# VectorE's operands from PSUM in a four-part graph network: one-hot numbers, attention products and exponentials

## The edit

In the second phases of "sum" and "attr" the numbers 0..124 are copied once per pass to PSUM bank 0 (free after the last eviction), and `one_hots` reads them there. "msg" keeps reading them from SBUF. In the attention the product of K and Q is written back over Q in PSUM, the product with the edge's row stays there, and the head sums read it there; the next Q into that bank therefore waits until the clamp of two groups before. ScalarE writes the spread exponentials twice: to SBUF for TensorE as before, and to PSUM banks 4 and 5 for VectorE's product with V, behind a wait for that product two groups before; the signal to VectorE comes after the second.

```diff
--- before.py
+++ after.py
@@ -827,9 +827,11 @@
                 laps(pe, TRIPS, sums)
 
             def attn(n):
-                def q_of(g, q, at_):
+                def q_of(g, q, at_, fresh=False):
 
                     pe.wait_ge(q_hot, g + 1)
+                    if not fresh:
+                        pe.wait_ge(score_ready, g - 1)
                     for k in range(PER):
                         last = pe.matmul(ps[:, 6 + q % 2, k * P:(k + 1) * P], oht_r[0:NT, q % 2, k, :],
                                          big[0:NT, ds(at_ + RE * NODES_PAD, P)], start=True, stop=True)
@@ -847,7 +849,7 @@
                     last.then_inc(attn_sums, 1)
 
                 for q, at_ in enumerate(tiles_of(PE_E, NAT_D, 0, 2)):
-                    q_of(q, q, at_)
+                    q_of(q, q, at_, True)
 
                 def lap(i, first, last):
                     at_ = tiles_of(PE_E, NAT_D, i * Q + 2, Q if not last else Q - 2)
@@ -1092,6 +1094,10 @@
                         act.wait_ge(score_ready, g + 1)
 
                         act.activation(sc_r[:, q, :, :], heads[:, q, :].unsqueeze(2)
+                                       .to_broadcast([P, PER * HEADS, DH]), ACT.Exp, scale=1.0 / DH ** 0.5)
+                        if not (first and q < 2):
+                            act.wait_ge(attn_ready, g - 1)
+                        act.activation(ps[:, 4 + q % 2, :].rearrange("p (h d) -> p h d", d=DH), heads[:, q, :].unsqueeze(2)
                                        .to_broadcast([P, PER * HEADS, DH]), ACT.Exp, scale=1.0 / DH ** 0.5)\
                            .then_inc(exp_done, 1)
                 laps(act, ATRIPS, lap)
@@ -1437,10 +1443,12 @@
                     dve.memset(T(HT, NODES_PAD, AX), 0.0)
                 ch.link(dve.memset(T(AC, NODES_PAD)[:, N:], 0.0))
 
+                numbers = iota[:, 0:NT] if way == "msg" else ps[:, 0, 0:NT]
+
                 def one_hots(g, r, fresh):
                     if not fresh:
                         dve.wait_ge(seg_done, base + g - RING + 1)
-                    dve.tensor_tensor(hots[:, r, :, :], iota[:, 0:NT].unsqueeze(1).to_broadcast([P, UNIT, NT]),
+                    dve.tensor_tensor(hots[:, r, :, :], numbers.unsqueeze(1).to_broadcast([P, UNIT, NT]),
                                       node[w][:, ds(g * UNIT, UNIT)].unsqueeze(2).to_broadcast([P, UNIT, NT]),
                                       ALU.is_equal).then_inc(onehot_ready, 1)
 
@@ -1463,6 +1471,9 @@
                 dve.wait_ge(rows_mm, base + GROUPS)
                 if w == "s":
                     dve.wait_ge(src_in, 16 * 3)
+                if way != "msg":
+                    dve.wait_ge(evicted, base + GROUPS)
+                    ch.link(dve.tensor_copy(numbers, iota[:, 0:NT]))
                 one_hots(0, 0, True)
                 one_hots(1, 1, True)
                 if way == "msg":
@@ -1504,6 +1515,9 @@
                 def quads(q):
                     return gath[:, q, :].rearrange("p (k f) -> p k f", f=D)
 
+                def q_bank(q):
+                    return ps[:, 6 + q % 2, :].rearrange("p (k f) -> p k f", f=D)
+
                 def add(g, q, at_):
                     dve.wait_ge(attn_sums, g + 1)
                     ch.wait()
@@ -1513,17 +1527,16 @@
                 def times_q(g, trip, q):
                     dve.wait_ge(kv_in[q], 16 * PER * trip)
                     dve.wait_ge(q_rows, g + 1)
-                    sch.mark(dve.tensor_tensor(quads(q), kv_r[:, q, :, 0:D],
-                                               ps[:, 6 + q % 2, :].rearrange("p (k f) -> p k f", f=D), ALU.mult))
+                    sch.mark(dve.tensor_tensor(q_bank(q), kv_r[:, q, :, 0:D], q_bank(q), ALU.mult))
 
                 def times_eh(trip, q):
                     dve.wait_ge(eh_in[q], 16 * trip)
                     sch.wait()
-                    sch.mark(dve.tensor_tensor(quads(q), quads(q), eh_r[:, q, :, :], ALU.mult))
+                    sch.mark(dve.tensor_tensor(q_bank(q), q_bank(q), eh_r[:, q, :, :], ALU.mult))
 
                 def head_sums(q):
                     sch.wait()
-                    sch.mark(dve.tensor_reduce(heads[:, q, :], gath[:, q, :].rearrange("p (h d) -> p h d", d=DH),
+                    sch.mark(dve.tensor_reduce(heads[:, q, :], ps[:, 6 + q % 2, :].rearrange("p (h d) -> p h d", d=DH),
                                                mybir.AxisListType.X, ALU.add))
 
                 def clamp(q):
@@ -1534,7 +1547,7 @@
 
                 def times_scores(g, q):
                     dve.wait_ge(exp_done, g + 1)
-                    sc = sc_r[:, q, :, :].rearrange("p (k h) d -> p k (h d)", k=PER)
+                    sc = ps[:, 4 + q % 2, :].rearrange("p (k f) -> p k f", f=D)
                     dve.tensor_tensor(quads(q), kv_r[:, q, :, D:2 * D], sc, ALU.mult).then_inc(attn_ready, 1)
 
                 def lap(i, first, last):
```

## The computation

```python
# part 0, four layers ("sum"):   agg = segment_sum(x[src], dst);  h = (1+eps)*x + agg; linear, batch norms, relu
# part 1, one layer ("attr"):    agg = segment_sum(x[dst side] @ WT + edge_attr_64 @ T, src)
# part 2, four layers ("msg"):   agg = segment_sum(relu(x[src] + ea), dst);  h = x + agg; two linears, layer norm
# part 3, attention:
score = K[src] * Q[dst] / sqrt(dh) * Eh              # 8 heads of 16
score = exp(clip(score.sum(-1, keepdims=True), -5, 5))
wV = segment_sum(V[src] * score, dst);  Z = segment_sum(score, dst)
h = x + wV / (Z + 1e-6);  batch norm;  layer norm
```

## The kernel as it stood

| what | value |
|---|---|
| time, median of 3 | 11347.94 us (11338.14 to 11354.34) |
| the profiled execution: its time, its span | 11339.58 us, 11337.8 us |
| mean granted clock of TensorE | 0.815 |
| busy over the span | PE 8202.7, DVE 6768.6, POOL 4934.6, ACT 3718.6 us |

### Its profile

How to read it: one execution, slowest core, us unless ns; L and a number is a source line. 1 busy time by engine, 2 the same in 40 slices (tenths; PEclk the granted TensorE clock), 3 DMA queues, 4 the chain that set the end, 5 groups by cost and what they waited for, 6 DMA issues and landing times.

```text
span 11337.8 us, 217788 instructions
## 1 busy us (share of the span) xinstructions
PE 8202.7 (72%) x56538; PEld 7321.7 (65%) x56539; DVE 6768.6 (60%) x15646; ACT 3718.6 (33%) x7526; POOL 4934.6 (44%) x4705
## 2 busy tenths in 40 slices
PE   4699870776977878764898977878779765656663
PEld 3466650776867768754798867768669655555553
DVE  5567750455555555565464596695885875555555
ACT  0122210402504206024401545546445343333333
POOL 0677777154171360540053062260450626565662
PEclk7555555888998999887999999999999987777776
DMA  9666669784965757952996996997979954444445
GB/s 332 186 197 196 201 168 18 266 204 132 318 176 193 256 161 264 367 188 67 286 387 239 347 335 245 341 336 251 335 255 329 332 176 130 125 128 125 128 125 69
DMA packets 1830029, 2527.05 MB, mean 223 GB/s; under 512 B 523347, under 2 KB 1053109, under 8 KB 1829497
## 3 DMA queue, kind: packets, MB, share of 16 engines
q1 hardware_dynamic: 1292060, 1275.33, 36.3%
q0 software_dynamic: 318912, 1049.17, 28.8%
q10 hardware_dynamic: 218909, 200.87, 6.4%
HBM read 1640.52 MB, written 955.49 MB: 229 GB/s over the span
## 4 chain that ended last, share of the span: by engine, by line
PE 24%; issue 12%; DVE 6%; ACT 4%; another core or an unknown queue 3%; SPq 2%; DVEq 1%; DMA 1%; ACTq 0%; POOL 0%; POOLq 0%
PE ps L803 9%; PE ps L820 9%; PE ps L823 2%; SPq L590 2%; PE ps L843 2%; PE ps L845 1%; DVE gath L1450 1%; ACT gath L1068 1%; ACT onehot L1078 1%; ACT big L1204 1%; ACT gath L1094 1%; ACT onehot L1082 0%; PE ps L834 0%; DVE gath L1522 0%
## 5 line engine op out<-in xcount | busy, mean ns | idle before, releaser
L706 POOL DMA_INDIRECT gath<-msg_units,unit_at_d x2176 | 2282.8, 1049 | 3743.2 <-DMA msg_units<-gath 2709.0
L820 PE MATMUL ps<-onehot,gath 128*128 128x125 f32 x18224 | 2613.1, 297 | 925.2 <-issue 451.6
L820 PEld LDWEIGHTS ps<-onehot,gath 128*128 128x128 f32 x18224 | 2340.4, 205 | 1189.3 <-issue 944.3
L803 PE MATMUL ps<-big,onehot 125*128 x19584 | 2272.9, 278 | 486.8 <-issue 427.7
L803 PEld LDWEIGHTS ps<-big,onehot 125*128 125x128 f32 x19584 | 2230.5, 193 | 531.8 <-issue 526.0
L1425 DVE TENSOR_SCALAR onehot<-row_b,part 125x512 f32<-125x512 uint8 x2448 | 1187.1, 486 | 1184.0 <-PE ps L803 1134.6
L1049 ACT ACTIVATE gath<-ps 128x512 f32<-128x512 f32 x2448 | 1461.5, 597 | 1298.0 <-PE ps L803 784.2
L1443 DVE TENSOR_TENSOR onehot<-iota,node_d 128x500 f32<-128x500 f32 x2176 | 1463.4, 673 | 192.0 <-issue 158.2
L716 POOL DMA_INDIRECT big<-kv_table,src_at x1088 | 1096.0, 1007 | 893.6 <-DVE gath L1538 412.0
L1457 DVE TENSOR_TENSOR big<-big,ps 128x125 f32 x2448 | 686.5, 280 | 880.0 <-PE ps L820 636.7
L678 POOL DMA_INDIRECT rec<-big,idx_ring x832 | 977.6, 1175 | 363.7 <-issue 285.8
(11 more groups left out here) (216 smaller groups left out, 9301.1 us busy)
## 6 DMA issues: line engine op xcount, KB each, us to landing
msg_units<-gath SPq DMA_DIRECT2D x2176, 256.0 KB, 4.7
big<-ea_units SPq DMA_DIRECT2D x1088, 256.0 KB
row_b<-node_row_s ACTq DMA_DIRECT2D x544, 256.0 KB
ea_units<-rec SPq DMA_DIRECT2D x16, 4352.0 KB
rec<-gath SPq DMA_DIRECT2D x272, 256.0 KB, 6.9
big<-rec SPq DMA_DIRECT2D x272, 256.0 KB
big<-in_attr_t SPq DMA_DIRECT2D x208, 256.0 KB
rec<-big SPq DMA_DIRECT2D x1, 43296.0 KB, 153.8
```

What stands on the lines that cost most here:

```text
L706: pool.indirect_dma_start(att_slot(q) if way == "attr" else gath[:, q, :], None, units, bass.IndirectOffsetOnAxis(ap=unit_at[w][:, g:g + 1 ...
L803: ins = pe.matmul(ps[:, r, c], onehot[0:NT, r, c], big[0:NT, ds(at_[q] + NA * NODES_PAD, D)], start=True, stop=True)
L820: ins = pe.matmul(ps[:, RING + r, 0:NT], x, hots[:, r, j, :], start=j == 0, stop=j == UNIT - 1)
```

## Forecast, written ahead of the run

It took GpSimd's gathers as nearest to setting the pace in "sum" and TensorE as setting it in "attr". 11348 less 85 ("sum") less 30 (attention) gave 11233 us, between 11150 and 11330; faster 0.83.

## On the chip

The edit cost 0.92% of the run time.

| kernel | median | against the kernel before, same chips |
|---|---|---|
| before | 11347.28 us (6 runs) | |
| changed | 11451.04 us (11436.32 to 11459.79, 6 runs) | 1.0092 [1.0079, 1.0105] |

The change costs 104 us. Gathers by their start times in the two traces say where: from the first to the last gather, the second phases of the four "sum" passes took 400.7, 401.6, 401.5 and 404.7 us before and 404.3, 402.4, 403.6 and 404.7 us after; "attr" 470.8 and 470.2 us; the attention 1833.1 us before and 1934.1 us after. All of the cost is in the attention, and "sum" gained nothing.

What follows compares the result with a forecast made beforehand.

Steps and rivals of the forecast that it cites:

- Gathers get shorter where VectorE reads PSUM: Second phase of "sum" and attention: gathers fall from 1.06 to about 0.95 us and from 1.01 to 0.95 us.
- 85 of the at most 120 us: Four "sum" passes: shorter gathers save 120 us at most, counted as 85 us since TensorE and VectorE sometimes delay GpSimd.
- 30 us net: Attention: shorter gathers save 65 us at most, against a mostly hidden 0.61 us exponential per group and TensorE's wait.
- The way named for the other side: Attention after each drained ring: second exponential fully on the chain, 166 us more, about 11430 us; slower given 0.10.
- TensorE's wait for the clamp is mostly hidden: Attention: this wait counts against the shorter gathers but is mostly hidden; no size of its own.
- Nothing from VectorE's own instructions: VectorE's instructions last 0.68 and 0.67 us either way, so no gain or loss was expected from them.
- The copies and the wait for the last eviction are hidden: Copies of the numbers to PSUM and that wait lie under stores GpSimd waits for anyway; no time counted.

Runs made afterwards that it cites:

- another form of ScalarE's wait: An extra one-column copy on ScalarE carries its wait for TensorE's sums; added to the kernel before (1.0005) and the changed kernel (1.0100).

## Looking back

### Why the prediction was wrong

The forecast was 11233 us, 115 us faster; measured were 11451 us, 104 us slower. Main cause: both things done to the attention cost time, and each about as much as the other: the second exponential alone 61 us (ratio 1.0055 [1.0039, 1.0072]), the products in PSUM alone 63 us (1.0051 [1.0035, 1.0068]). The gathers that the change shortens were not what the kernel waited for, so nothing came in against it. How the exponential costs its time is read from the waits; how the products cost theirs stays open. Point by point:

- *Gathers get shorter where VectorE reads PSUM: "sum" 1.06 to 0.95 us, attention 1.01 to 0.95 us.* Right: 1061 to 948 ns and 1010 to 953 ns. The Trainium skill, "VectorE: DVE Perf Modes", section "Two Vector instructions with no wait between them", says that VectorE reads its second SBUF tensor input through an interface shared with GpSimd; the traces agree, with gathers of 948 ns where no such instruction is left and 1061 ns where it was.
- *In "sum" GpSimd comes nearest to setting the pace, so 85 of the at most 120 us are gained.* The first failed step: nothing came. With the numbers in PSUM alone the kernel took 11341.19 us against 11336.54 us (1.0005 [0.9995, 1.0014]), and the 29 us that the gathers saved in one stretch came back as 29 us more of waiting for TensorE. GpSimd had waited for TensorE already, for 28 of 240 us; the forecast read that as a part of the time instead of as the sign that another loop ends last. In 380 us of one such pass TensorE waited 62 us for VectorE's one-hots and VectorE 126 us for TensorE's sums, which points to that pair; no run shortened it.
- *In the attention shorter gathers and a hidden exponential give 30 us net: exponentials are used one group later.* The second failed step. The lag of one group did not hide even the first exponential: in 500 us of the kernel before VectorE's product with V waited 63 us for it, since ScalarE came to it late, after its wait for TensorE's sums and the one-hots of a later group (one exponential began 13.2 us after the clamp that it needs). GpSimd in turn waited for that product for 106 of the 500 us. So 0.58 us put ahead of the signal counted. The exponential to PSUM first, with the signal on it, still cost 34 us (1.0026 [1.0017, 1.0036]): about half of the 61 us is the signal's delay. That the rest comes of ScalarE starting its next one-hot later is likely and not shown. The way named for the other side had the second exponential wholly on the path for 166 us; that was the right place at nearly three times the 61 us measured, a group growing by 0.22 us and not by 0.61 us. Its total of 11430 us is near the measured 11451 us by luck: it took in 85 us of gain that did not come and left out the 63 us of the products.
- *TensorE's wait for the clamp is mostly hidden.* Right: the wait alone gave 1.0000 [0.9990, 1.0010].
- *Nothing from VectorE's own instructions.* Right of their durations (the three that moved to PSUM last 687 to 692 ns, and 678 to 686 ns before, some 0.02 us a group or 6 us in all), wrong as a reason to count the products as free: the third failed step, a term of nothing that measured 63 us. With the products in PSUM alone TensorE's batches hold long steps of 2.28 us per group with no wait that the profile names, against 1.90 us before. But two kernels without the products there, with the same time per group within 0.02 us, have 1.55 and 2.00 us of them, so these steps are not shown to be the cost. Slowing GpSimd by 0.115 us per group did not bring the time back (1.0053 [1.0037, 1.0070]), nor did another form of ScalarE's wait in the whole change (1.0100 [1.0083, 1.0117], where the kernel before with that form had 1.0005). Loading the edges' rows earlier gave 1.0036 [1.0021, 1.0050], which overlaps the products' own interval. That the products in PSUM cost 63 us is measured; by what stays open.
- *The copies and the wait for the last eviction are hidden.* Right within the 5 us by which the numbers alone differ from the kernel before, which its interval does not tell from zero.

### What to carry to other kernels

An engine that is busy for 70% of a stretch and waits a little for another is not yet the one that sets the pace: look for the pair that wait for each other, and count a saving on a third engine as zero until that pair is shown to have slack. Moving VectorE's operands to PSUM does speed up GpSimd's gathers beside it, by 5 to 11% here, but pays only where the gathers end last; a copy of data made for it by another engine has its price in a loop: 61 us here ahead of the signal, 34 us behind it. An engine that works in order hides nothing behind a lag of one group while it stands in a wait for another engine first. Take a change of three parts apart before believing in its mechanism: here the part that looked safest cost as much as the one that looked risky.

### What the runs showed of the hardware

- TensorE can issue in steps of 0.7, 1.4 or 2.1 us inside a batch of matmuls with no semaphore to wait for, where the same batch otherwise runs at 0.11 us a step at the full granted clock (1.00 from 10515.3 to 10516.1 us with the products alone). In the attention these steps are 1.90 us of each group's 6.75 us before the change, more than any single saving looked for here. In nine of eleven kernels they occur only while ScalarE executes nothing, and in the two with another form of its wait all but 3 us of 457 and of 580 us do. SyncE's instructions of 0.7 us become more in the kernels with the products in PSUM (267 us of 1700 us, 73 us before), a little over half of that time inside TensorE's long steps. The cause was not found, and the size of the steps does not go with the time of the kernel.
- A semaphore that TensorE raises at the end of a batch can come late, in step with these: the last matmul of one batch is recorded at 10515.41 us, its semaphore at 10520.92 us, and VectorE starts at 10520.94 us.
- Three VectorE instructions of 512 columns in float32 last 684, 679 and 686 ns with their operands in SBUF and 692, 687 and 691 ns with product and input in PSUM, so the place made next to no difference to them.
